# Score operands of an attention kernel prepared two slots further ahead, with a second buffer for the transposed input and for the terms in DRAM

**Trace summary.** One profiled execution on the slowest core, in us unless ns is written; L12 is line 12 of the kernel. 1 busy time (PEld: TensorE's weight loads), 2 busy tenths in 40 slices (PEclk: granted clock), 3 DMA queues, 4 the chain that ended last, 5 costly groups with the idle time before them and its releaser, 6 DMA issues.

```text
span 812.1 us, 17592 instructions
## 1 busy us (share of the span) xinstructions
PE 686.1 (84%) x5568; PEld 303.7 (37%) x5568; DVE 553.5 (68%) x2510; ACT 556.6 (69%) x1217; POOL 464.6 (57%) x842
## 2 busy tenths in 40 slices
PE   2288889989898989989898989899898989899854
PEld 0123234434344334434444434334344444333233
DVE  3476877877775777867777777778777777758020
ACT  2227777877786877868787877778787878667511
POOL 2345655748483765738484766748484847535211
PEclk9999989999998999999999999999999999989785
DMA  6424242333223241332224242423323342300200
GB/s 200 126 65 130 70 128 49 113 85 102 78 64 109 69 128 48 113 81 68 91 71 129 70 128 54 135 58 103 88 70 92 70 128 70 119 26 22 82 13 14
DMA packets 58108, 70.29 MB, mean 87 GB/s; under 512 B 5792, under 2 KB 43552, under 8 KB 57888
## 3 DMA queue, kind: packets, MB, share of 16 engines
q1 hardware_dynamic: 58016, 69.16, 29.8%
HBM read 29.03 MB, written 27.26 MB: 69 GB/s over the span
## 4 chain that ended last, share of the span: by engine, by line
PE 42%; POOL 16%; DMA 12%; SPq 10%; ACT 10%; issue 6%; DVE 3%; POOLq 0%; ACTq 0%; DVEq 0%
PE pv L391 11%; DMA aug<-terms 8%; PE p L359 6%; SPq L288 6%; PE shared L419 5%; PE shared L463 4%; POOL qk_rest L847 4%; POOL parts L849 4%; PE p L375 4%; SPq L310 4%; PE shared L471 3%; DMA terms<-parts 3%; POOL probs L800 3%; ACT probs L510 3%; ACT xn L571 2%
## 5 line engine op out<-in xcount | busy, mean ns | idle before, releaser
L640 DVE CUSTOM_DVE_ANT_0 spill<-p,causal 128x128 bf16<-128x128 f32 (+3 forms) x1024 | 448.3, 485 | 161.5 <-PE p L359 159.3
L510 ACT ACTIVATE probs<-p 128x512 f32<-128x512 f32 (+2 forms) x768 | 369.2, 530 | 69.9 <-PE p L375 69.3
L800 POOL TENSOR_SCALAR_AFFINE_SELECT probs<-probs 128x512 f32<-128x512 f32 x256 | 161.6, 637 | 239.1 <-ACT probs L510 209.1
L359 PE MATMUL p<-aug 48*128 48x256 bf16 (+3 forms) x1024 | 236.1, 314 | 60.4 <-DMA aug<-terms 41.4
L375 PE MATMUL p<-aug 51*128 51x512 bf16 (+3 forms) x1024 | 226.3, 311 | 15.1 <-ACT probs L510 9.6
L391 PE MATMUL pv<-probs,v_aug 128*32 128x512 f32 (+3 forms) x2048 | 199.9, 464 | 1.0 <-ACT o_t L518 1.0
L359 PEld LDWEIGHTS p<-aug 48*128 48x128 bf16 x1024 | 70.9, 96 | 236.7 <-DVE rmax L640 121.4
L640 DVE DVE_READ_ACCUMULATOR2_ANT rmax<- 128x1 f32 x1024 | 84.7, 83 | 0.1
L375 PEld LDWEIGHTS p<-aug 51*128 51x128 bf16 x1024 | 67.9, 95 | 42.3 <-ACT probs L510 30.4
L391 PEld LDWEIGHTS pv<-probs,v_aug 128*32 128x32 f32 x2048 | 41.0, 109 | 60.2 <-issue 55.4
L438 PE MATMUL shared<-ident,o_t 128*128 128x128 f32 x256 | 42.1, 287 | 6.5 <-DVE attn L683 5.8
(11 more groups left out here) (70 smaller groups left out, 764.5 us busy)
## 6 DMA issues: line engine op xcount, KB each, us to landing
aug<-terms SPq DMA_DIRECT2D x128, 192.0 KB, 3.7
terms<-parts SPq DMA_DIRECT2D x32, 384.0 KB, 3.1
terms<-parts SPq DMA_DIRECT2D x32, 256.0 KB, 3.2
qk_sw<-qk SPq DMA_DIRECT2D x30, 256.0 KB, 3.6
terms<-parts SPq DMA_DIRECT2D x32, 128.0 KB, 3.1
aug<-nmax_t SPq DMA_DIRECT2D x256, 3.0 KB
w_qkv<-w_all SPq DMA_DIRECT2D x16, 192.0 KB, 2.2
x_sb<-in_x SPq DMA_DIRECT2D x8, 256.0 KB, 5.7
```

What stands on the lines that cost most here:

```text
L359: last = pe.matmul(out[:, n_, :], aug[row:row + TERM_ROWS, 0, pair, qt * P:(qt + 1) * P], aug[row:row + TERM_ROWS, 1, pair, 0:length], sta ...
L510: act.activation(dst, src, ACT.Exp).then_inc(exp_done, 1)
L640: last = dve.tensor_tensor_reduce(out=spill[:, g % 2, GH * P * (qt * (qt + 1) // 2) + j * length:GH * P * (qt * (qt + 1) // 2) + (j + 1) * ...
L800: pool.affine_select(out=blk, in_=blk, compare_op=ALU.is_ge, fill=0.0, base=0, pattern=[[0, GH], [1, P]], channel_multiplier=-1).then_inc( ...
```

**Starting point.**

- median of three runs: 813.87 us (809.06 to 814.45)
- profiled execution: 814.23 us, span 812.1 us
- TensorE (PE) busy: 686.1 us, 84%
- ScalarE (ACT) busy: 556.6 us, 69%
- VectorE (DVE) busy: 553.5 us, 68%
- GpSimd (POOL) busy: 464.6 us, 57%
- mean granted clock of TensorE: 0.954
- chain that ended last: PE 42%, POOL 16%, DMA 12%, SPq 10%, ACT 10%
- fetches of `aug` from `terms_d`: 128 of 192 KB, 3.7 us from issue to landing
- stores to `terms_d`: 96, 3.1 to 3.2 us from issue to landing

**Computes.**

```python
x = x + attn_a(layernorm(x))      # scores / sqrt(8), causal softmax, output projection
x = x + ffn(layernorm(x))
x = x + attn_b(layernorm(x))      # rotary embedding, scores / sqrt(128), causal softmax
x = x + ffn(layernorm(x))
# ffn: x_prev = x shifted by one position
#   xr = mu_r * x + (1 - mu_r) * x_prev ;  xk = mu_k * x + (1 - mu_k) * x_prev
#   out = sigmoid(xr @ W_r) * (relu(xk @ W_k) ** 2 @ W_v)
```

**Modification.** The entries xn_t (transpose of the normalised input), qproj and kproj move from slot 0, where they were for unit u+1, to slot 2 for unit u+2. Their layer-norm statistics move from slot 2 to slot 0 and the normalisation from slot 3 to slot 1; the rotation moves from slot 1 to slot 3, and the split into parts from slots 1 and 2 to slot 3 and slot 0. The store of the terms is issued in slot 0 instead of slot 3, into one of two buffers; the transposed input has two buffers as well. Q, K, V and output weights are read in `w_all` and no longer copied for each unit.

```diff
 ROUNDS = [
-    [(1, "xn_t", 1, 0), (2, "attn_t", -2, 0), (4, "max_t", -1, 3), (5, "oproj", -2, 0), (8, "qproj", 1, 0),
-     (10, "kproj", 1, 0)],
+    [(2, "attn_t", -2, 0), (4, "max_t", -1, 3), (5, "oproj", -2, 0)],
     [(3, "fx_t", -2, 0), (5, "max_t", 0, 0), (8, "fk", -2, 0), (10, "fr", -2, 0)],
-    [(4, "max_t", 0, 1), (7, "fv", -2, 0)],
+    [(1, "xn_t", 2, 0), (4, "max_t", 0, 1), (7, "fv", -2, 0), (8, "qproj", 2, 0), (10, "kproj", 2, 0)],
...
-        xn_t = sb("xn_t", [P, SEQ])
+        xn_t = [sb(f"xn_t{i}", [P, SEQ]) for i in range(2)]
-        terms_d = nc.dram_tensor("terms", (2, len(Q_TERMS), P, SEQ), BF16).ap()
+        terms_d = nc.dram_tensor("terms", (2, 2, len(Q_TERMS), P, SEQ), BF16).ap()
...
+        def weight(v, k):
+
+            at = (layer_of(v) * 4 + k) * DM
+            return w_all[:, at:at + DM]
...
 # sync: send_terms(v)
-                    sp.wait_ge(aug_in[g], due(sp, v * 32))
+                    sp.wait_ge(aug_in[g], due(sp, (v - 1) * 32))
...
 # sync: body(u)
                 fetch_terms(u, 1)
                 put_max(u - 1, 3)
-                swap(u + 1)
+                send_terms(u + 1)
                 fetch_terms(u, 2)
                 put_max(u, 0)
-                load_wo(u - 1)
                 fetch_terms(u, 3)
                 put_max(u, 1)
-                send_terms(u + 1)
+                swap(u + 2)
+                fetch_terms(u + 1, 0)
                 put_max(u, 2)
-                fetch_terms(u + 1, 0)
-                load_w(u + 2)
...
 # tensor: qproj, kproj (vproj and oproj alike)
-                        pe.wait_ge(w_in, due(pe, (v + 1) * 16))
-                    last = pe.matmul(shared[:, :], w_qkv[:, tile_t(w)], xn_t[:, :], start=True, stop=True)
+                    last = pe.matmul(shared[:, :], weight(v, w), xn_t[v % 2][:, :], start=True, stop=True)
...
 # scalar: body(u)
-                        if (s, i) in ((1, 11), (2, 1)):
-                            cast_part(u + 1, 0, s - 1)
-                        if s == 2 and i in (5, 7):
+                        if (s, i) == (3, 11):
+                            cast_part(u + 2, 0, 0)
+                        if (s, i) == (0, 1):
+                            cast_part(u + 1, 0, 1)
+                        if s == 0 and i in (5, 7):
                             cast_part(u + 1, 1, i // 2 - 2)
-                        if s == 3 and 4 <= i < 4 + TILES and active(u + 2):
+                        if s == 1 and 4 <= i < 4 + TILES and active(u + 2):
                             normalise(u + 2, 0, x_at(u + 2), i - 4)
...
 # vector: body(u)
-                        if s == 1 and i in (0, 1):
-                            rotate_cos(u + 1, i)
+                        if s == 3 and i in (0, 1):
+                            rotate_cos(u + 2, i)
-                        if s == 2 and 2 <= i < 2 + TILES:
-                            first_stats(u + 2, i - 2)
-                        if s == 2 and i == 6:
+                        if s == 0 and 1 <= i < 1 + TILES:
+                            first_stats(u + 2, i - 1)
+                        if s == 0 and i == 5:
                             mean_var(u + 2, 0)
...
 # gpsimd: body(u)
                         if s == 0:
                             if i == 8:
                                 inv_std(u - 2, 1)
-                        if s == 1:
-                            if i == 3:
-                                rotate(u + 1, 1)
-                            if i == 6:
-                                rotate(u + 1, 2)
-                        if s == 2:
-                            if i == 1:
-                                square(u - 2)
                             if i in (1, 3):
                                 rest(u + 1, 0, i // 2)
                             if i in (6, 8):
                                 rest(u + 1, 1, i // 2 - 3)
+                        if s == 1:
+                            if i == 1:
+                                inv_std(u + 2, 0)
+                        if s == 2:
+                            if i == 1:
+                                square(u - 2)
                         if s == 3:
                             if i == 2:
                                 add_ffn(u - 2)
-                            if i == 1:
-                                inv_std(u + 2, 0)
+                            if i == 3:
+                                rotate(u + 2, 1)
+                            if i == 6:
+                                rotate(u + 2, 2)
```

More of the change, by code:

```diff
@@ L108, in build @@
         w_all = sb("w_all", [P, LAYERS * 4 * DM])
-        w_qkv = sb("w_qkv", [P, 3 * DM])
-        w_o = sb("w_o", [P, DM])
         w_ffn = sb("w_ffn", [P, 3 * DM])
@@ L171, in build @@
         x_ready = sem("x_ready")
-        w_in, wo_in, swap_in = sem("w_in"), sem("wo_in"), sem("swap_in")
+        swap_in = sem("swap_in")
         aug_in = [sem(f"aug_in{g}") for g in range(GROUPS)]
@@ L245, in _ @@
             load_x(1, x_in[1])
-            sp.wait_ge(w_all_in, 16)
             sp.wait_ge(setup, SETUP)
[L249 to L262, removed]
             def swap(v):
@@ L287, in send_terms @@
                         else parts[:, part:part + n, side, :]
-                    sp.dma_start(terms_d[side, t0:t0 + n].rearrange("t p n -> p t n"), src).then_inc(terms_out, 16)
+                    sp.dma_start(terms_d[v % 2, side, t0:t0 + n].rearrange("t p n -> p t n"), src).then_inc(terms_out, 16)
             def fetch_terms(v, g):
@@ L295, in fetch_terms @@
                 sp.wait_ge(p2_full, due(sp, (v - 1) * (P2_UNITS * GROUPS) + P2_UNITS * (g + 1)))
-                src = terms_d.rearrange("s t (d par pair) n -> par (t d) s pair n", par=2, d=DH)
+                src = terms_d[v % 2].rearrange("s t (d par pair) n -> par (t d) s pair n", par=2, d=DH)
                 for par in range(2):
@@ L343, in _ @@
             pe.wait_ge(const_in, 32)
+            pe.wait_ge(w_all_in, 16)
             def pass1(u, g, i):
@@ L423, in shared_round @@
                     for t in range(TILES):
-                        last = pe.matmul(shared[:, tile_t(t)], xn_t[:, tile_t(t)], w_qkv[:, tile_t(2)], start=True, stop=True)
+                        last = pe.matmul(shared[:, tile_t(t)], xn_t[v % 2][:, tile_t(t)], weight(v, 2), start=True, stop=True)
                 elif name == "max_t":
@@ L445, in shared_round @@
                     pe.wait_ge(taken["attn_t"], due(pe, v + 1))
-                    pe.wait_ge(wo_in, due(pe, (v + 1) * 16))
                     if before:
@@ L449, in shared_round @@
                     for t in range(TILES):
-                        last = pe.matmul(shared[:, tile_t(t)], attn_t[:, tile_t(t)], w_o[:, :], start=True, stop=True)
+                        last = pe.matmul(shared[:, tile_t(t)], attn_t[:, tile_t(t)], weight(v, 3), start=True, stop=True)
                 elif name == "fx_t":
@@ L524, in take @@
                 if name == "xn_t":
-                    act.wait_ge(made["vproj"], due(act, v))
+                    act.wait_ge(made["vproj"], due(act, v - 1))
                     act.wait_ge(made["xn_t"], due(act, v + 1))
-                    act.copy(xn_t[:, :], shared[:, :]).then_inc(taken[name], 1)
+                    act.copy(xn_t[v % 2][:, :], shared[:, :]).then_inc(taken[name], 1)
                 elif name in ("qproj", "kproj"):
```

**After the run.** The edit cost 3.9% of the run time.

The changed kernel is slower: 841.77 us, the median of four runs (840.69 to 845.12), against 811.46 us for the kernel before, a ratio of 1.0387 with a 95% interval of 1.0319 to 1.0455. The profiled execution has a span of 839.1 us, 27.0 us more than before.

What follows compares the result with a forecast made beforehand. TensorE was taken to bound the steady state, with a hole at the unit's first slot. Net 1.8 - 0.7 - 0.6 + 2.0 = 2.5 us for each of 15 units, some 38 us, less 3 at the start: about 779 us, range 752 to 804.

Steps and rivals of the forecast that it cites:

- The 1.8 us go.: At the unit's first slot, the first score product's wait for the fetch of `aug` disappears, gaining 1.8 us a unit.
- On the same engine, so their TensorE time is only moved.: Transposes and projections of the unit after move to slot 2, still on TensorE; no cost was counted for this.
- 0.7 us for qproj behind fv.: In slot 2, qproj at step 8 waits until VectorE empties the bank fv filled at step 7: 0.7 us lost.
- 0.6 us for the crowded slots.: Cosine products and rotations added to slot 3, and four ScalarE normalisations added to slot 1, cost 0.6 us a unit.
- About 2 us of clock come back.: If TensorE no longer idles at the unit boundary, its granted clock recovers, gaining about 2 us a unit.
- 3 us at the start.: At the kernel's start, unit 1's projections now come before unit 0's fetch, costing 3 us.
- The way named for a slower end: Waits for fv's bank and the swap before GpSimd's masks exceed 3 us, slot 2's clock drops: 829 us; slower: chance 0.07.

**Why the prediction was wrong.**

The prediction was 779 us: the wait for the fetch goes, the full clock comes back, and moved TensorE work costs nothing. The kernel took 841.77 us instead of 811.46. Times by slot below are means of ten units in the middle of the profiled executions, where no single unit is named.

The main cause: the transposes and the two projections stood in slot 0, which they lengthened by less than their own time, and were moved to slot 2, which they lengthen by more; and slot 0, emptied of them, is followed by a fall of TensorE's clock. In the kernel before, with one product added in slot 3 to hold the clock, slot 0 takes 10.64 us with these entries and 9.95 us in the last unit, where they are missing: 2.2 us of TensorE's busy time were worth 0.7 us. In the changed kernel slot 2 takes 11.13 us with them and 8.63 us where they are missing. Slot 0 did not even keep the 0.7 us, because the statistics and the split into parts that came in their place cost 0.9 (9.95 us without them, 10.88 with them). With TensorE busy 8.07 of 10.89 us in slot 0, the granted clock falls in each unit of the steady part, to a mean of 0.76 in slot 1. When two products of the size of the projections were put back into slot 0 of the changed kernel, to be read by nobody, slot 0 took 10.89 us as without them, the clock was 1.00 in slot 1, which took 12.78 instead of 14.38 us, and the whole kernel took 825.93 us with more work.

Point by point:

- *"The 1.8 us go."* Right for the wait: in the steady units the first score product no longer waits for the terms. Of its 1.8 us the slot got 1.3 back (12.57 to 11.31 us).
- *"On the same engine, so their TensorE time is only moved."* This step failed. The prediction read TensorE's 42.13 busy us of a 46.40 us unit as a bound on the unit, and did not ask slot by slot whether TensorE was what ended each. Slot 0 fell by 0.5 us on average and not at all at full clock; slot 2 rose by 2.1 (9.02 to 11.13 us). Moving fv one step earlier gave 1.0 of these back, and TensorE was then busy 9.99 of slot 2's 10.18 us: the rest is the moved work itself.
- *"0.7 us for qproj behind fv."* Right in size: qproj waited 0.9 us a time for VectorE to empty the bank that fv had filled, and with fv one step earlier slot 2 lost 0.96 us and the kernel came to a ratio of 1.0216.
- *"0.6 us for the crowded slots."* Near in size, but a wait was left out. Slot 3 took 11.31 us with the rotation of a later unit and 10.42 us in the last but one unit, where it is missing. Slot 1 paid nothing for its four normalisations of the unit after next: at full clock and without the wait it took 12.23 us, against 12.21 before. The wait is this: in slot 0 the output projection feeds `x_mid` (the input of the feed-forward part), its statistics and `nbias` (the bias of its normalisation), and ScalarE, in its fixed order, stands 2.0 us a unit at this normalisation with the exponentials behind it. With that normalisation alone put off, slot 1 fell by 1.2 us and the ratio to 1.0188; where repeated products held the clock, putting it off was worth 0.55 us. Late normalisation and early fv together gave 1.0019.
- *"About 2 us of clock come back."* Failed in both halves, and by size the largest miss. In the kernel before, the price was read from a unit in which the clock fell. There slot 0 does take up to 2.5 us more (13.2 against 10.7), but only four of ten units in the middle had a fall. With one product set into the wait, which held the clock in these units of its profiled execution, slot 0 took 0.8 us less on average and the unit 0.6 (ratio 0.9918). In the changed kernel the clock falls in each unit of the steady part, and 1.6 us of slot 1 came back when it was held. So 0.8 us of falls went from slot 0 and some 1.6 came in slot 1, where 2.0 had been counted as a gain.
- *"3 us at the start."* It was 7.5 us: the first fetch stands in the queue behind the swap of unit 1, which waits for unit 1's projections.

In sum, per unit: slot 0 -0.5, slot 1 +2.2 (1.6 of which came back with the clock), slot 2 +2.1, slot 3 -1.3, together +2.5 us where -2.5 was forecast. The way named for a slower end, with fv's bank, the landing of the swap and a fall of the clock in slot 2, had the bank right; GpSimd waited only 3.5 us in ten units for the swap, and the fall came in slot 1 behind an emptied slot 0.

On the clock the trace agrees with the Trainium skill, "TensorE: Matmul & The Clock Gate", Part 1, which says that the throttled state is the default and that activity releases it: added products raised the mean granted clock from 0.925 to 0.969.

What stays open: which link of the chain in slot 0 (attn_t's copy on ScalarE, VectorE's row maxima behind `x_mid`) sets the 9.95 us that the slot takes without any of the moved work; and how low the start could be with another order of the queue.

**What to carry to other kernels.**

Before work is moved between stages of a fixed schedule, ask of each stage whether the engine that does the work is what ends it. Here the same 2.2 us of TensorE work freed 0.7 us of the slot that it left and cost 2.5 us of the slot in which it arrived; and work of other engines that moves the other way has its price too. The last trips of a loop, in which some entries are missing, show what those entries cost. Average a clock penalty over several periods before it is priced: its size in one unit was right here, and its frequency was not. A cheap test of whether a stage has room is to repeat some of the work in it: if the stage's time stays the same, it had room.

**What the runs showed of the hardware.**

Adding matrix products made a kernel faster: 29 us of unread work, two products of 1.1 us in each of 13 units, brought the changed kernel from a ratio of 1.0387 to 1.0124. In the changed kernel the granted clock fell to 0.50 for a part of slot 1 in each steady unit although no single wait of TensorE in slot 0 was longer than 1.2 us; TensorE had been busy for 8.07 of the slot's 10.89 us, in many short stretches. With the two products in the slot it was busy for 9.81 us, and the clock did not fall in any of these units. In the kernel before, the clock fell in four of ten units that do the same work in the same execution.
